# A two-layer graph network on one core: the source score looked up per edge in the sort, with the record's fields repeated and read in pairs

## The diff under test

The one-hot of an edge's source, which the sort already has for the place, also looks up the source's four scores, from a table beside that of the destination's. Both tables are split into three bf16 parts whose sum is the float32 value, and each is looked up by three bf16 products, with a bf16 one-hot; the place's table stays float32, so a third pass of ScalarE copies the source's half of the one-hot to float32. The mask product grows from 5 to 9 rows of 49 columns a tile, and one reduction covers two PSUM banks. The sum of both scores and the leaky ReLU are taken per edge in the sort. The rows per source (head_d) and their scatter and load are gone; the softmax stage finds the runs by comparing neighbouring source numbers. The record grows from 72 to 80 words: seven fields and an end word stand before the attributes and are repeated behind them, so that one read of 14 words takes the fields behind one record's attributes and before the next one's. The buffer for descriptors of dynamic transfers is set to 8192.

```diff
-F_SD, F_LOW, F_DLOW, F_DHIGH, F_IDX, REC = ED, ED + 4, ED + 5, ED + 6, ED + 7, ED + 8
+F_A, F_DLOW, F_DHIGH, F_SRC, F_LOW, F_IDX = 0, HEADS, HEADS + 1, HEADS + 2, HEADS + 3, HEADS + 4
+F_EA, FW = F_IDX + 1, F_LOW
+F_AGAIN = F_EA + ED
+REC = F_AGAIN + FW
-HF = HEADS + 1
-LK = HF * NB
+HF, LF = HEADS + 1, 2 * HEADS + 1
+LK = LF * NB
...
+            def near_of(act, g, par):
+                act.activation(low_two[:, par, :, :], low_two[:, par, :, :], ACT.Relu, bias=ones[:, 0:1], scale=-1.0).then_inc(s_near, 1)
+                act.wait_ge(s_near, g + 1)
+                act.activation(low[:, par, :], low_two[:, par, 0, :], ACT.Copy).then_inc(s_low, 1)
...
-                        act.activation(low[:, par, :, :], low_row[:, par, :, :], ACT.Abs, bias=minus_part[:, 0:1]).then_inc(s_far, 1)
+                        act.activation(low_two[:, par, :, :], low_row[:, par, :, :], ACT.Abs, bias=minus_part[:, 0:1]).then_inc(s_far, 1)
                         act.wait_ge(s_far, g + 1)
-                        act.activation(low[:, par, :, :], low[:, par, :, :], ACT.Relu, bias=ones[:, 0:1], scale=-1.0).then_inc(s_low, 1)
+                        near_of(act, g, par)
...
+                    def found(g, par, b):
+                        v.wait_ge(s_lk, g * NBANK + (b + 1))
+                        two = lk[:, 2 * (b % 2):2 * (b % 2) + 2, 0:LK].rearrange("p k (f a) -> p k f a", a=NB)
+                        v.tensor_reduce(look[:, par, 2 * b:2 * b + 2, :], two, X, ALU.max).then_inc(s_red, 1)
...
+                        v.tensor_tensor(score[:, par, :, :], look[:, par, :, 1:HF], look[:, par, :, HF:LF], ALU.add).then_inc(s_score, 1)
+                        v.tensor_tensor(place[:, at, :], look[:, par, :, 0], rank[:, par, :], ALU.add)
+                        v.wait_ge(s_score, g + 1)
+                        for copy in (0, F_AGAIN):
+                            ins = v.scalar_tensor_tensor(out=rec[:, at, :, copy + F_A:copy + F_A + HEADS], in0=score[:, par, :, :],
+                                                         scalar=SLOPE, in1=score[:, par, :, :], op0=ALU.mult, op1=ALU.max)
...
                     def looked(g, par, b):
-                        if not first(g):
-                            pe.wait_ge(s_red, (g - 1) * NBANK + (b + 1))
+                        if not (first(g) and b < 2):
+                            pe.wait_ge(s_red, g * NBANK + (b - 1))
                         for k in range(2):
                             j = 2 * b + k
                             slots = slice(j * P, (j + 1) * P)
-                            to = lk[b][:, k * LK:(k + 1) * LK]
+                            to = lk[:, 2 * (b % 2) + k, 0:LK]
                             pe.matmul(to, hx[0:R_END, par, slots], mask[0:R_END, :], start=True, stop=False, skip_group_check=True)
                             of = tab[:, par, j - 1, :] if j else tab[:, 1 - par, G - 1, :]
-                            pe.matmul(to[:, 0:NB], low[:, par, 0, slots], of, start=False, stop=True, skip_group_check=True)
-                            mm = pe.matmul(to[:, NB:LK], low[:, par, 1, slots], tab_sd[:, :, :].rearrange("p h a -> p (h a)"),
-                                           start=False, stop=True, skip_group_check=True)
+                            pe.matmul(to[:, 0:NB], low[:, par, slots], of, start=False, stop=True, skip_group_check=True)
+                            for s in range(2):
+                                for third in range(THREE):
+                                    mm = pe.matmul(to[:, (1 + s * HEADS) * NB:(1 + (s + 1) * HEADS) * NB], low_two[:, par, s, slots],
+                                                   thirds_s[:, third, s, :], start=False, stop=third == THREE - 1, skip_group_check=True)
                         mm.then_inc(s_lk, 1)
...
+                twos = rec_d.rearrange("s f -> (s f)")[F_AGAIN:F_AGAIN + SLOTS * REC].rearrange("(p i w) -> p i w", p=P, w=2 * REC)
...
                     for k in range(CH):
-                        sp.dma_start(fld[:, k * SC:(k + 1) * SC, :], recs[:, k * SC:(k + 1) * SC, F_SD:F_IDX]).then_inc(s_in[k], 16)
-                    sp.wait_ge(s_lr, 1)
+                        sp.dma_start(fld[:, k * SC:(k + 1) * SC, :].rearrange("p (i t) f -> p i (t f)", t=2),
+                                     twos[:, k * SC // 2:(k + 1) * SC // 2, 0:2 * FW]).then_inc(s_in[k], 16)
+                    sp.wait_ge(s_lr, CH)
...
-                    for a in range(NB):
-                        pool.indirect_dma_start(head_d, bass.IndirectOffsetOnAxis(ap=head_i[:, a:a + 1], axis=0),
-                                                head[:, a, :], None).then_inc(s_heads, 16)
...
-                    act.wait_ge(s_heads, 16 * NB)
-                    act.dma_start(hd[:, :, :], head_d[0:SLOTS, :].rearrange("(p c) f -> p c f", p=P)).then_inc(s_hd, 16)
+                    act.dma_start(edge_of[1:P, 0, :], recs[0:P - 1, S - 1, F_SRC:F_SRC + 2]).then_inc(s_ek, 16)
+                    act.dma_start(edge_of[0:P - 1, 1, :], recs[1:P, 0, F_SRC:F_SRC + 2]).then_inc(s_ek, 16)
...
+                    def taken(k):
+                        v.wait_ge(s_in[k], 16)
...
+                            ins = v.tensor_tensor(fwd[:, at], fld[:, at, F_SRC], fld[:, lo - 1:hi - 1, F_SRC], ALU.is_equal)
...
+                        for h in range(HEADS):
+                            ins = v.tensor_tensor_scan(hd[:, h, at], no_head[:, at], al[:, h, at], hd[:, h, lo - 1:lo] if k else 0.0,
+                                                       ALU.mult, ALU.max)
...
-    nc = bacc.Bacc("TRN2", target_bir_lowering=False, num_devices=1)
+    nc = bacc.Bacc("TRN2", target_bir_lowering=False, num_devices=1, dynamic_dma_scratch_size=8192)
```

More of the change, by code:

```diff
@@ L148, in build @@
         s_go = sem("pool_begun")
[L150 to L153, removed]
         with ExitStack() as edges:
@@ L158, in build @@
             dst_i = sb("dst_i", [P, NG, G], I32, edges)
-            meta = sb("meta", [P, NG, G, 3], F32, edges)
-            tab_sd = sb("tab_sd", [P, HEADS, NB], F32, edges)
+            meta = sb("meta", [P, NG, G, 4], F32, edges)
+            tab_s = sb("tab_s", [P, 2, HEADS, NB], F32, edges)
             iota_b = sb("iota_b", [P, P], BF16, edges)
@@ L170, in build @@
             pad = sb("pad", [P, FILL, REC], F32, edges)
-            low = sb("low", [P, 2, 2, GE], F32, edges)
+            low_words = sb("low_words", [P, 4 * GE], F32, edges)
+            low = low_words[:, 0:2 * GE].rearrange("p (k e) -> p k e", k=2)
+            low_two = low_words[:, 2 * GE:4 * GE].bitcast(BF16).rearrange("p (k s e) -> p k s e", k=2, s=2)
             hx = sb("hx", [P, 2, GE], BF16, edges)
@@ L238, in build @@
                 bits_b = sb("bits_b", [P, 2, NG * G], I32, ctx)
-                low_flat = low[:, :, :, :].rearrange("p k s e -> p (k s e)")
-                bits = [low_flat[:, k * NG * G:(k + 1) * NG * G].bitcast(I32) for k in range(2)] + [bits_b[:, k, :] for k in range(2)]
+                bits = [low_words[:, k * NG * G:(k + 1) * NG * G].bitcast(I32) for k in range(2)] + [bits_b[:, k, :] for k in range(2)]
                 src_p, dst_p = (a[:, :, :].rearrange("p g j -> p (g j)") for a in (src_i, dst_i))
@@ L294, in _ @@
                     pool.wait_ge(s_iota, 4)
-                    pool.memset(pad[:, :, F_SD:F_SD + HEADS], FAR).then_inc(s_pad, 1)
+                    for at in (0, F_AGAIN):
+                        pool.memset(pad[:, :, at + F_A:at + F_A + HEADS], FAR).then_inc(s_pad, 1)
+                        pool.memset(pad[:, :, at + F_DLOW:at + F_SRC + 1], -1.0).then_inc(s_pad, 1)
                     pool.memset(pad[:, :, F_LOW:F_IDX], -1.0).then_inc(s_pad, 1)
@@ L321, in _ @@
                     link(v.tensor_scalar(pick[:, :], iota[:, 0:NB], digit[:, 0:1], None, ALU.not_equal))
-                    v.tensor_scalar(mask[:, 0:NB], pick[:, :], from_dst[:, 1:2], None, ALU.mult)
-                    v.tensor_scalar(mask[:, NB:LK].rearrange("p (h a) -> p h a", h=HEADS), row(pick[:, :], P, HEADS, NB),
+                    v.tensor_scalar(mask[:, 0:HF * NB].rearrange("p (h a) -> p h a", h=HF), row(pick[:, :], P, HF, NB),
+                                    from_dst[:, 1:2], None, ALU.mult)
+                    v.tensor_scalar(mask[:, HF * NB:LK].rearrange("p (h a) -> p h a", h=HEADS), row(pick[:, :], P, HEADS, NB),
                                     from_dst[:, 0:1], None, ALU.mult)
@@ L501, in _ @@
                         step(NB - 5 + s)
-                        far = act.activation(low[:, 0, s, :], low_row[:, 0, s, :], ACT.Abs, bias=minus_part[:, 0:1])
+                        far = act.activation(low_two[:, 0, s, :], low_row[:, 0, s, :], ACT.Abs, bias=minus_part[:, 0:1])
                     far.then_inc(s_far, 1)
                     act.wait_ge(s_far, 1)
[L505 to L508, removed]
+                    step(NB - 3)
+                    step(NB - 2)
+                    near_of(act, 0, 0)
                     step(NB - 1, last=True)
```

(112 more changed lines are left out.)

100 lines of the change are left out of this document (40 added, 60 removed).

## The computation

```python
h = (relu(layernorm(x)) @ W).reshape(N, 4, 32)
s_src, s_dst = einsum(h, a_src), einsum(h, a_dst)          # 4 scores a node
alpha = leaky_relu(s_src[row] + s_dst[col], 0.2)           # row = src, col = dst
m = maximum(segment_max(alpha, row), 0)
ex = exp(alpha - m[row])
denom = segment_sum(ex, row) + (E - deg)[:, None] * exp(-m)
out = segment_sum(ex / denom[row] * h[col], col) + bias
```

## Baseline

| what | us |
|---|---|
| time, median of 3 (5110.46 to 5112.29) | 5110.57 |
| profiled execution, its own time | 5110.71 |
| its span in the trace | 5108.9 |
| busy in the span: TensorE / VectorE / ScalarE / GpSimd | 4345.7 / 3661.0 / 2783.5 / 3091.6 |
| stretch 1200 to 2100 (sort): TensorE / VectorE / ScalarE / GpSimd busy of 900 | 734.21 / 574.82 / 463.80 / 683.50, granted clock 0.90 |
| stretch 2200 to 2430 (softmax): the same of 230 | 7.83 / 150.40 / 28.11 / 48.62 |
| stretch 2900 to 4900 (gather): the same of 2000 | 1971.47 / 1441.85 / 1109.23 / 1412.01, granted clock 1.00 |

### Its profile

The page is one execution under the profiler, slowest core; times in us unless marked ns, Lnnn a source line. Parts: engine busy times, 40 slices in busy tenths (PEclk is TensorE's granted clock), DMA queues, the critical chain, the costliest instruction groups (busy, mean ns, idle before and its releaser), DMA issues. The chain is left out here.

```text
span 5108.9 us, 108209 instructions
## 1 busy us (share of the span) xinstructions
PE 4345.7 (85%) x28948; PEld 3529.7 (69%) x28949; DVE 3661.0 (72%) x8041; ACT 2783.5 (54%) x4137; POOL 3091.6 (61%) x3237
## 2 busy tenths in 40 slices
PE   6988888888887888700699989999999999999999
PEld 5776767766666666600588857777777777777777
DVE  9866666666666666629999977777777777777776
ACT  4454555555545455401899975555555555555554
POOL 0277777777777777750000017777777777777774
PEclk9998988889888889855799999999999999999999
DMA  9755555555555555597200036666666666666665
GB/s 395 272 140 132 132 132 131 131 133 130 132 132 130 133 128 134 147 94 19 64 0 0 0 114 159 157 159 160 159 158 159 160 158 157 159 160 158 157 160 138
DMA packets 1141502, 698.77 MB, mean 137 GB/s; under 512 B 908506, under 2 KB 947412, under 8 KB 1141340
## 3 DMA queue, kind: packets, MB, share of 16 engines
q1 hardware_dynamic: 800588, 327.50, 32.1%
q0 software_dynamic: 128960, 269.22, 17.5%
q10 hardware_dynamic: 211920, 101.66, 6.8%
HBM read 553.89 MB, written 144.15 MB: 137 GB/s over the span
## 5 line engine op out<-in xcount | busy, mean ns | idle before, releaser
L1140 POOL DMA_INDIRECT g_q<-q_d,g_aux x1612 | 1529.6, 949 | 1260.6 <-DMA q_d<-g_q 769.8
L596 POOL DMA_INDIRECT rec_d<-rec,place x1563 | 1509.4, 966 | 488.5 <-issue 474.8
L1382 ACT ACTIVATE g_hid<-g_q 128x512 f32<-128x512 f32 x808 | 506.6, 627 | 946.2 <-DVE g_q L1250 930.3
L703 PE MATMUL lk<-tab_sd,low 128*128 128x196 f32 x3136 | 980.0, 397 | 0.0
L1250 DVE TENSOR_TENSOR g_q<-g_hp,g_q 128x512 f32<-128x512 f32 x808 | 556.1, 688 | 482.2 <-DMA g_q<-q_d,g_aux 291.0
L1471 PE MATMUL g_hp<-pw_words 128*128 x3232 | 872.8, 393 | 0.0
L1483 PE MATMUL g_ap<-g_hid,g_oh 128*128 128x256 f32 x3232 | 839.7, 382 | 13.6 <-DVE agg L1264 10.8
L576 ACT ACTIVATE equal<-rk,minus_two 128x512 bf16<-128x512 f32 x392 | 259.6, 685 | 942.2 <-DMA rec_d<-rec,place 691.3
L631 DVE TENSOR_REDUCE rank<-equal 128x4 f32<-128x512 bf16 x392 | 260.6, 683 | 692.0 <-ACT equal L576 691.9
L1264 DVE TENSOR_TENSOR agg<-agg,g_ap 128x256 f32 x1616 | 671.2, 415 | 96.4 <-PE g_ap L1483 38.0
L1471 PEld LDWEIGHTS g_hp<-pw_words 128*128 128x128 f32 x3232 | 582.1, 190 | 196.0 <-issue 134.1
(11 more groups left out here) (254 smaller groups left out, 5582.1 us busy)
## 6 DMA issues: line engine op xcount, KB each, us to landing
low_row<-rows_d SPq DMA_DIRECT2D x392, 256.0 KB
g_ea<-rec_d SPq DMA_DIRECT2D x404, 128.0 KB
g_lrow<-low_row_d SPq DMA_DIRECT2D x202, 256.0 KB, 4.4
rec<-in_ea ACTq DMA_DIRECT2D x196, 256.0 KB
rec_d<-pad ACTq DMA_DIRECT2D x49, 864.0 KB, 6.5
hx_row<-rows_d SPq DMA_DIRECT2D x392, 98.0 KB
g_q<-q_d,g_aux POOLq DMA_INDIRECT x1612, 3.6
rec_d<-rec,place POOLq DMA_INDIRECT x1563
```

The source lines that it names most:

```text
L596: pool.indirect_dma_start(rec_d, bass.IndirectOffsetOnAxis(ap=place[0:n, at, j:j + 1], axis=0), rec[0:n, at, j, :], None).then_inc(s_sc[at ...
L703: mm = pe.matmul(to[:, NB:LK], low[:, par, 1, slots], tab_sd[:, :, :].rearrange("p h a -> p (h a)"), start=False, stop=True, skip_group_ch ...
L1140: pool.indirect_dma_start(qg[:, par, j, :], None, q_d, bass.IndirectOffsetOnAxis(ap=aux[:, par, j, F_IDX - F_LOW:REC - F_LOW].bitcast(I32) ...
L1382: act.activation(hid[:, u, :, :], qg[:, par, 2 * u:2 * u + 2, :], ACT.Relu).then_inc(s_hid, 1)
```

## Timing with the edit

Run time went down by 0.96%.

| what | before | after |
|---|---|---|
| time, median (us) | 5110.51 | 5061.09 (5059.63 to 5065.95) |
| ratio after/before, 95% interval | | 0.9904 (0.9892 to 0.9916) |
| span of the profiled execution (us) | 5108.9 | 5063.0 |
| mean granted TensorE clock over the span | 0.927 | 0.972 |

What follows compares the result with a forecast made beforehand. The prediction took a ScalarE and TensorE loop of 10.45 us a group to overtake GpSimd's 10.1 in the sort. 5111 + 77 (sort) - 73 (softmax) + 8 (filling), rounded up to 5125 us; range 5045 to 5220.

Steps and rivals of the forecast that it cites:

- The pace of the sort: Sort of the edges: GpSimd's scatters at 10.1 us a group would be overtaken, costing 60 to 90 us in all.
- a loop of ScalarE's passes and TensorE's look-ups of four tiles: Sort: this round trip would take 10.45 us a group against GpSimd's 10.1, costing 0.3 to 0.45 us a group.
- the four tiles: Sort, TensorE's look-ups within the loop: 3.9 us, at 0.94 to 0.97 us per tile of 128 edges.
- six score products: Sort, TensorE's look-up: six bf16 products replace the 0.40 us float32 one, at 0.099 us each, 0.59 us a tile.
- The clock held: Condition on the sort's forecast cost of 60 to 90 us: TensorE's granted clock does not fall.
- The softmax stage: Start of the softmax: paired reads bring field chunks 17 us apart, not over 31; subtraction of maxima at about 2304, 73 us saved.
- The start: Before the sort: filling the wider record adds perhaps 8 us.
- one-sentence rival: Sort stays at GpSimd's 10.1 us as TensorE overlaps six loads better; only softmax saving shows, about 5045 us; faster overall 0.38.

## Afterwards

### Why the prediction was wrong

The forecast was 5125 us, slightly slower, with even odds on slower; the measured time is 5061 us. The main cause of the measured gain is the first part of the softmax stage, 67.4 us shorter (175.6 to 108.2 us from the stage's begin to the subtraction of the maxima), against a sort that begins 20 us later and then keeps its pace. The gain needed both halves of the change: with the fields read singly again the changed kernel took 5123.8 us, and with paired reads alone in the old kernel 5130.1 us, both slower than the 5111.7 us of the kernel before on the same chip. Each has the later start, and the first part of its softmax stage took 169.8 and 175.9 us.

**The pace of the sort: the step that failed.** The prediction said that a loop of ScalarE's passes and TensorE's look-ups of four tiles would take 10.45 us a group and overtake GpSimd's 10.1, for 60 to 90 us (77 us in the sum, though 10.45 less 10.1 in 196 groups is 69). The loss measured was zero: GpSimd made 711 scatters in 900 us of the sort before and after. The loop is there, but takes 9.90 us. The timeline of the changed kernel, ScalarE and then TensorE in one round of it:

```profile
1504.84 0.69 ACT L578 ACTIVATE equal<-rk,minus_two 128x512 bf16<-128x512 f32 x1 [2.72 <-PE rk L705]
1505.42 1.99 ACT L565 ACTIVATE low_words<-low_row,minus_part 128x2048 bf16<-128x2048 bf16 x1
1507.45 2.00 ACT L217 ACTIVATE low_words<-low_words,ones 128x2048 bf16<-128x2048 bf16 x1
1509.48 1.06 ACT L219 ACTIVATE low_words<-low_words 128x1024 f32<-128x1024 bf16 x1
...
1514.74 0.69 ACT L578 ACTIVATE equal<-rk,minus_two 128x512 bf16<-128x512 f32 x1 [2.65 <-PE rk L705]
```

```profile
1510.67 0.36 PE L715 MATMUL lk<-mask,hx 122*128 122x441 bf16 x1 [1.27 <-ACT low_words L219]
1510.86 0.32 PE L717 MATMUL lk<-tab,low_words 128*128 128x49 f32 x2
1511.02 0.67 PE L720 MATMUL lk<-thirds_s,low_words 128*128 128x196 bf16 x6
1511.53 0.35 PE L715 MATMUL lk<-mask,hx 122*128 122x441 bf16 x1
...
1514.09 0.38 PE L701 MATMUL rk<-not_below,ident_b 128*128 128x512 bf16 x1
```

From ScalarE's clearing of the PSUM bank of the rank product to its next clearing in the same place of the loop: 1514.74 - 1504.84 = 9.90 us. ScalarE's part up to TensorE's start is 5.83 us (5.9 forecast), the rank product 0.65 us (0.65), the four tiles 1514.09 - 1510.67 = 3.42 us where 3.9 were forecast. That is the mis-sized term: a tile takes 0.855 us, not 0.97. The mask and place products came as estimated (1510.67 to 1511.02, 0.35 us), but six score products take 1511.53 - 1511.02 = 0.51 us, 0.085 each. The prediction took 0.099 from the weights stage, where the same shape ran, and then rounded 0.94 up to 0.97 on no row. Its 0.099 was a mean over a stretch in which TensorE also waited. The weight loads there in the kernel before:

```profile
2561.84 2.07 PEld L1415 LDWEIGHTS g_ap<-pw_words 128*128 128x128 bf16 x24 [0.31 <-ACT pw_words L1310]
...
2564.22 2.07 PEld L1415 LDWEIGHTS g_ap<-pw_words 128*128 128x128 bf16 x24 [0.31 <-ACT pw_words L1310]
```

From one batch of 24 to the next are 2.38 us, or 0.099 each, but 0.31 us of that is a wait for ScalarE. The loads themselves take 2.07/24 = 0.086 us each, as in the sort after. With 0.086 the prediction's own sum is 5.9 + 4 x 0.87 + 0.65 = 10.0 us, below GpSimd's 10.13. An error of 0.1 us in a term that stands four times in a loop moved the loop across that pace.

It was a close matter: with one more ScalarE pass of 1.06 us in each group the kernel took 5384.5 us. And with two of three score products left out in each table it took 5063.2 us, so the added products cost nothing that shows. The clock held, as the prediction asked: 0.99 in the sort, up from 0.90.

**The softmax stage: near in size, with a condition left out.** Forecast 73 us saved, measured 67.4. The chunks were put at 17 us each and come about 18.3 us apart, the first 20.7 us after the stage began. Reading the fields of two records in one packet took the spacing of the chunks from 33.6 to 18.3 us, so half the packets took 0.55 of the time. What the forecast did not say is that before, the head rows and the fields each held the stage almost alone. It priced the whole gain by the fields, which came near only because the head rows went too. The Trainium skill ("DMA: Bandwidth & Descriptors", section "Why small descriptors are slow (HBM only)") puts a fixed overhead on each packet; the trace agrees, since a chunk of 52,224 packets of 28 bytes took 33.6 us and the same fields in 26,112 packets of 56 bytes 18.3 us.

**The start: under-sized.** Forecast 8 us for filling a wider record, measured 20 at the first scatter. The first stage was already near its transfers' limit: 369 GB/s in its first 197 us before, with the DMA engines busy for 0.92 of them, and 395 GB/s and 0.99 after. The old kernel with only a record of 80 words instead of 72 began its sort 14.3 us later and took 12.6 us more. By the trace this comes out at the stage's end: the second stage began at 214.1 instead of 198.7 us, when SyncE had issued its last store of node rows. Before, this queue kept up with ScalarE and waited 41.7 us for it in all. After, it began its 49 stores at 118.14 instead of 99.71 us, never had to wait for ScalarE, and issued the last 21 in 32.02 us, about 1.5 us each. SyncE's queue at the stage's end, before and after:

```profile
183.10 15.12 SPq L277 DMA_DIRECT2D h_d<-xs  x6
```

```profile
181.66 32.02 SPq L280 DMA_DIRECT2D h_d<-xs  x21
```

The other 4 us of the 20 lie in the first group: VectorE splits the tables (214.16 to about 216.1) before TensorE may begin, and the group then has more products. Its first tiles come 1.65 us apart after and 1.29 before, twice the later spacing. Before, the granted clock there was 0.50 (199 to 204 us). After, the row for 216.5 to 222 us reads 1.00, so that the lower clock held there too is taken from the spacing alone. Some of the 20 us is spread between executions: with the fields read singly, which changes nothing up to there, the first scatter came at 228.3 and not 229.8 us.

**The rival side.** The prediction's one-sentence rival, the sort at GpSimd's pace and the time near 5045 us, is what happened to the sort. Its reason, that TensorE overlaps the six weight loads better, holds by half: they took less time than forecast, but no less than the same loads took in the weights stage. The time came out 16 us above 5045; the traces have 12 us more at the start and 6 us less saved in the softmax stage.

### What to carry to other kernels

Where one engine paces a loop, find the longest round trip through the others and size it term by term from starts of consecutive instructions in the same kind of loop; a repeated term wrong by 0.1 us decides a verdict when the margin is 0.2 us. Take the time of one instruction from a run of them without a pause: a count over a longer stretch holds the waits of that stretch as well. If the result is that close, give the two outcomes as separate cases, each with its own time. Where a stage waits on two chains of like length, price the removal of each alone and of both: here taking out the head rows gave 6 us of the stage, halving the packets none, and both together 67.

### What the runs showed of the hardware

- Packets of 28 bytes, read from device memory, cost about what packets of 56 bytes do: with 16 DMA engines, 33.6 us x 16/52,224 = 10.3 ns for one and 18.3 us x 16/26,112 = 11.2 ns for the other.
- TensorE's granted clock in the sort rose with its load, at the same pace of groups: 0.86 with one product per table (660.57 us busy of 900), 0.90 before (734.21), 0.99 after the change (789.19). The Trainium skill ("TensorE: Matmul & The Clock Gate", Part 1) says that the chip sets this clock by how busy TensorE has lately been; these three rows agree. With an extra ScalarE pass, in which TensorE waited up to 2.4 us a group for its one-hots, the clock was 0.94 at 723.59 us busy, higher than before at less busy time. So the mean busy time of a stretch does not give its clock where the pace of the groups differs (11.7 us there, 10.13 in the three).
- A delay put into a loop through TensorE can cost more than itself: 1.06 us of added ScalarE work, of which 0.86 us should have shown over GpSimd's pace, cost 1.63 us a group. That the lower clock is the reason is not shown.
- GpSimd's scatter of 128 rows took 966 ns for rows of 288 bytes and for rows of 320 bytes, and 0.30 us of issue stood before the next in both.
